# Graph network on one core: the closing step of each layer in five groups, with batch statistics, centred weights and the own edges' messages on GpSimd

## What was changed

`finish` takes five groups of five windows. The mean and the variance come from VectorE's `bn_stats` and `bn_aggr`. The next layer's weights are centred (the column mean is subtracted), so that the product with a row of y equals the product with the row less its mean; the row's scale is applied as ScalarE copies the product out of PSUM. TensorE so transposes the rows before they are normalised, and ScalarE normalises them, window by window, for the store. The transposed rows and products have four buffers each instead of two. The weights are loaded, extended by the logit columns and centred at the start of the edge stage before. GpSimd forms the own edges' messages and adds the bias to them; in the other attention layers it adds the bias to the residual at the end of the edge stage (in "self" it subtracts the ELU's 1 there). The last layer's output is stored group by group.

```diff
+def sum_columns(pe, cst, w_sb, to, formed, summed):
+    pe.wait_ge(formed, 9)
+    for k in range(2):
+        mm = pe.matmul(to[:, 0:NTC], cst[:, C_ONES:C_ONES + P], w_sb[:, k, :], start=(k == 0), stop=(k == 1))
+    mm.then_inc(summed, 1)
+def centre_columns(v, w_sb, sums, summed, centred):
+    v.wait_ge(summed, 1)
+    for k in range(2):
+        v.scalar_tensor_tensor(out=w_sb[:, k, :], in0=sums[:, 0:NTC], scalar=-1.0 / FEAT, in1=w_sb[:, k, :],
+                               op0=ALU.mult, op1=ALU.add).then_inc(centred, 1)
...
 def finish(...):
-        groups = ((0, 9), (9, 17), (17, WINDOWS)) if following else ((0, WINDOWS),)
+        groups = [(i * GROUP, (i + 1) * GROUP) for i in range(GROUPS)]
+        ahead = lambda w: min(WINDOWS, max((group_of(w) + 1) * GROUP, w + 2), w + 3)
...
+        @block.gpsimd
+        def _(gp):
+            if own_edge:
+                gp.wait_ge(own_scaled, 1)
+                for i, (lo, hi) in enumerate(groups):
+                    tg = t[:, lo:hi, :]
+                    gp.tensor_tensor(heads_of(tg), heads_of(nt[:, lo:hi, 0:FEAT]), per_head(m, lo, hi), ALU.mult)\
+                        .then_inc(own_products, 1)
+                    gp.wait_ge(own_products, i + 1)
+                    gp.tensor_tensor(tg, tg, g["bias"][:, :].unsqueeze(1).to_broadcast([P, GROUP, FEAT]), ALU.add)\
+                        .then_inc(own_terms, 1)
...
         @block.scalar
+            def normalise(w):
+                act.wait_ge(scales_ready, group_of(w) + 1)
+                act.activation(x_new[:, w, :], y[:, w, :], ACT.Identity, bias=offset[:, w:w + 1], scale=scale[:, w:w + 1])\
+                    .then_inc(normed, 1)
             def take_h(w):
...
+                    act.wait_ge(normed, w + 1)
+                    act.activation(nt[:, w, :], h_ps[w % TURNED][:, 0:NTC], ACT.Copy, scale=scale[:, w:w + 1]).then_inc(h_taken, 1)
...
+            for i, (lo, hi) in enumerate(groups):
+                if own_edge and i + 1 < GROUPS:
+                    exp(i + 1)
+                for w in range(lo, hi):
+                    while following and done < ahead(w):
+                        take_turned(done)
+                        done += 1
+                    if norm and w == lo:
+                        root(i)
+                    if norm:
+                        normalise(w)
+                    if following:
+                        take_h(w)
...
         @block.vector
+            def messages(i):
...
+                s.done(v.tensor_tensor(heads_of(yg), heads_of(yg), per_head(c, lo, hi), ALU.mult))
+                if not own_edge:
+                    s.settled(v)
+                    v.tensor_tensor(yg, yg, x[:, lo:hi, :], ALU.add).then_inc(y_ready, 1)
+                    return
+                tg = t[:, lo:hi, :]
+                v.wait_ge(own_terms, i + 1)
+                s.settled(v)
+                v.tensor_tensor(yg, yg, tg, ALU.add).then_inc(y_biased, 1)
+            def elu(i):
+                lo, hi = groups[i]
+                yg, tg = y[:, lo:hi, :], t[:, lo:hi, :]
+                v.wait_ge(exps_made, i + 1)
+                if norm:
+                    s.done(v.scalar_tensor_tensor(out=tg, in0=tg, scalar=1.0, in1=x[:, lo:hi, :], op0=ALU.min, op1=ALU.add))
                 else:
+                    s.done(v.tensor_scalar(tg, tg, 1.0, -1.0, ALU.min, ALU.add))
+                s.settled(v)
+                v.scalar_tensor_tensor(out=yg, in0=yg, scalar=0.0, in1=tg, op0=ALU.max, op1=ALU.add).then_inc(y_ready, 1)
+            def variances(i):
+                lo, hi = groups[i]
+                v.wait_ge(y_ready, i + 1)
+                for w in range(lo, hi):
+                    s.done(v.bn_stats(stats[:, w, :], y[:, w, :]))
+                s.settled(v)
+                for w in range(lo, hi):
+                    s.done(v.bn_aggr(moments[:, w, :], stats[:, w, :]))
+                s.settled(v)
+                v.tensor_scalar(scale[:, lo:hi], moments[:, lo:hi, 1], EPS, None, ALU.add).then_inc(variances_made, 1)
...
 def attention_edges(...):
...
+            if kind != "elu":
+                gp.wait_ge(residual_in, 16)
+                gp.wait_ge(bias_in, 16)
+                gp.wait_ge(weights_made, CHUNKS * 2)
+                for lo in range(0, WINDOWS, GROUP):
+                    xg = x[:, lo:lo + GROUP, :]
+                    if kind == "self":
+                        gp.tensor_scalar(xg, xg, -1.0, None, ALU.add).then_inc(residual_made, 1)
+                    else:
+                        gp.tensor_tensor(xg, xg, g["bias"][:, :].unsqueeze(1).to_broadcast([P, GROUP, FEAT]), ALU.add)\
+                            .then_inc(residual_made, 1)
```

More of the change, by code:

```diff
@@ L59 @@
 RING = 5
+TURNED = 4
 HOTS = 2
@@ L739, in take, with relation_edges @@
         return self.loaded
-def relation_edges(nc, tag, cst, d, dram, g, way, acc, xt, other):
+def relation_edges(nc, tag, cst, d, dram, g, way, acc, xt, other, following):
     with ExitStack() as ctx:
@@ L780, in relation_edges @@
             inverse = sb("inverse", [P, WINDOWS])
+            att = sb("att", [P, 2, FEAT])
+            prod = sb("prod", [P, 2, 2, FEAT])
+            w_sb = g["w_sb"]
+            w_in = sem("w_in")
+            w_formed = sem("w_formed")
+            w_summed = sem("w_summed")
+            w_centred = sem("w_centred")
         landed = g["landed"][tag]
@@ L822, in _ @@
                 load_x(sp, 0, i)
+            if not project:
+                load_weights(sp, d, following, w_sb, att, w_in)
             def store(n, tt):
@@ L887, in _ @@
                           start=True, stop=True).then_inc(iota_made, 1)
+                sum_columns(pe, cst, w_sb, loop_ps, w_formed, w_summed)
+                pe.wait_ge(w_centred, 2)
             def unit(n, u):
@@ L1047, in _, with load_weights, logit_weights @@
                     take_tiles(n, tt)
-def logit_weights(v, s, w_sb, att, prod, heads, w_in, count):
-    s.done(v.memset(w_sb[:, :, FEAT:NTC], 0.0))
-    v.wait_ge(w_in, count)
+def load_weights(sp, d, following, w_sb, att, w_in):
+    sp.dma_start(w_sb[:, :, 0:FEAT], d[following["w"]].rearrange("(k p) n -> p k n", p=P)).then_inc(w_in, 16)
+    for i, name in enumerate((following["a_src"], following["a_dst"])):
+        sp.dma_start(att[:, i, :], d[name].rearrange("(a f) -> a f", a=1).to_broadcast([P, FEAT])).then_inc(w_in, 16)
+def logit_weights(v, w_sb, att, prod, heads, w_in, formed):
+    v.wait_ge(w_in, 48)
+    v.memset(w_sb[:, :, FEAT:NTC], 0.0).then_inc(formed, 1)
     for i in range(2):
         for k in range(2):
-            s.done(v.tensor_tensor(prod[:, i, k, :], w_sb[:, k, 0:FEAT], att[:, i, :], ALU.mult))
-    s.settled(v)
+            v.tensor_tensor(prod[:, i, k, :], w_sb[:, k, 0:FEAT], att[:, i, :], ALU.mult).then_inc(formed, 1)
+    v.wait_ge(formed, 5)
     for i in range(2):
         for k in range(2):
-            s.done(v.tensor_reduce(w_sb[:, k, FEAT + 8 * i:FEAT + 8 * i + heads],
-                                   prod[:, i, k, :].rearrange("p (h d) -> p h d", h=heads), AX.X, ALU.add))
-    s.settled(v)
+            v.tensor_reduce(w_sb[:, k, FEAT + 8 * i:FEAT + 8 * i + heads],
+                            prod[:, i, k, :].rearrange("p (h d) -> p h d", h=heads), AX.X, ALU.add).then_inc(formed, 1)
+def sum_columns(pe, cst, w_sb, to, formed, summed):
[8 more added lines that the diff above has]
+                               op0=ALU.mult, op1=ALU.add).then_inc(centred, 1)
 def own_edges(v, s, nt, own):
@@ L1071, in own_edges, with finish @@
     s.settled(v)
-def finish(nc, tag, cst, kind, heads, d, dram, g, rows, acc, nt, x_to, out, following):
+def finish(nc, tag, cst, kind, heads, dram, g, rows, acc, nt, x_to, out, following):
     D = FEAT // heads
+    own_edge = kind in ("self", "elu")
+    norm = kind != "elu"
     with ExitStack() as ctx:
@@ L1080, in sb, with bank @@
             return ctx.enter_context(nc.sbuf_tensor(f"{tag}_{name}", shape, dt))
+        def bank(name):
+            return ctx.enter_context(nc.psum_tensor(f"{tag}_{name}", [P, 512], F32))
         sem = phase_semaphores(nc, tag, ctx)
+        x_new = acc[:, :, 0:FEAT]
         if kind == "relations":
-            t = sb("t", [P, WINDOWS, FEAT])
             sums_f, sums_b = rows
+            y = sums_f[:, :, 0:FEAT]
         else:
@@ L1091, in finish @@
             x = flat[:, REST_AT:REST_AT + WINDOWS * FEAT].rearrange("p (w f) -> p w f", f=FEAT)
-            bias = g["bias"]
-        xt = sb("xt", [P, 2, 2, P]) if following else None
+            y = x_new
+        w_sb = g["w_sb"]
         den = sb("den", [P, 2, WINDOWS * 8])
         m = sb("m", [P, WINDOWS * 4])
-        mean = sb("mean", [P, WINDOWS])
-        var = sb("var", [P, WINDOWS])
-        ps = [ctx.enter_context(nc.psum_tensor(f"{tag}_fin_ps{i}", [P, 512], F32)) for i in range(4)]
@@ L1099, in finish @@
-        vec = sem("vec")
-        to_scalar = sem("to_scalar")
-        from_scalar = sem("from_scalar")
```

(215 more changed lines are left out.)

83 lines of the change are left out of this document (13 added, 70 removed).

## The computation

```python
edge_index = jnp.stack([src, dst])
x = _layernorm(x + _L0_gnn_ref(x, ..., src, dst, edge_type_16, 0, 0), axis=-1)
x = _layernorm(x + _L1_gnn_ref(x, ..., edge_attr_3, edge_index), axis=-1)
x = _layernorm(x + _L2_gnn_ref(x, edge_index, ...), axis=-1)
x = _layernorm(x + _L3_gnn_ref(x, edge_index, ...), axis=-1)

def _layernorm(x, axis=-1, eps=1e-05):
    m = jnp.mean(x, axis=axis, keepdims=True)
    v = jnp.var(x, axis=axis, keepdims=True)
    return (x - m) / jnp.sqrt(v + eps)

def _L3_gnn_ref(x, edge_index, W, a_src, a_dst, bias):
    h = (x @ W.T).reshape(N, H, F)
    alpha = einsum(h[src], a_src) + einsum(h[dst], a_dst)
    alpha = jnp.where(alpha >= 0, alpha, 0.2 * alpha)
    exp_a = jnp.exp(alpha - segment_max(alpha, dst)[dst])
    alpha = exp_a / jnp.maximum(segment_sum(exp_a, dst)[dst], 1e-10)
    return segment_sum(h[src] * alpha[:, :, None], dst) + bias
# gat_conv of layer 2 adds a loop edge to each node: its own message is h[n] times its own weight
```

## Where the time went without the edit

| what | value |
|---|---|
| time, median of 3 runs | 4947.73 us (4944.04 to 4951.72) |
| the profiled execution's own time | 4948.93 us |
| its span | 4947.1 us |
| granted TensorE clock, mean | 0.812 |
| VectorE busy | 3460.2 us (70%) |
| TensorE busy | 3286.3 us (66%) |
| GpSimd busy | 2601.9 us (53%) |
| ScalarE busy | 817.3 us (17%) |

### Profiler output for the unedited kernel

One profiled execution on the slowest core, in us unless ns is written; L12 is line 12 of the kernel. 1 busy time (PEld: TensorE's weight loads), 2 busy tenths in 40 slices (PEclk: granted clock), 3 DMA queues, 4 the chain that ended last, 5 costly groups with the idle time before them and its releaser, 6 DMA issues. The chain is left out here.

```text
span 4947.1 us, 60517 instructions
## 1 busy us (share of the span) xinstructions
PE 3286.3 (66%) x12578; PEld 1945.6 (39%) x12578; DVE 3460.2 (70%) x8208; ACT 817.3 (17%) x1737; POOL 2601.9 (53%) x2668
## 2 busy tenths in 40 slices
PE   7999899996666546767676546565366563365662
PEld 2444455554444334444444323333233332233331
DVE  6688766665555548788877757787477787487777
ACT  2222100003566422122221200000100001100000
POOL 4000277776777526535350077773377770477770
PEclk9999999998888767878787768777678786677776
DMA  5322466666666545535352256564466662466662
GB/s 180 141 99 94 139 205 201 202 197 185 197 194 195 155 125 141 145 99 146 104 135 68 73 174 195 174 194 106 135 184 194 178 186 61 136 194 184 187 179 66
DMA packets 417604, 760.53 MB, mean 154 GB/s; under 512 B 81714, under 2 KB 235765, under 8 KB 417177
## 3 DMA queue, kind: packets, MB, share of 16 engines
q0 software_dynamic: 127872, 354.77, 27.2%
q1 hardware_dynamic: 274820, 349.81, 21.5%
q10 hardware_dynamic: 14610, 52.65, 2.6%
HBM read 576.61 MB, written 180.29 MB: 153 GB/s over the span
## 5 line engine op out<-in xcount | busy, mean ns | idle before, releaser
L708 POOL DMA_INDIRECT rows<-dram_nodes,src_idx x1760 | 1690.1, 960 | 1421.2 <-POOLq L1078 544.6
L1631 PE MATMUL att_sum_ps<-rows,att_onehot 128*128 128x265 f32 (+1 forms) x3520 | 1171.7, 459 | 56.3 <-ACT rows L1673 31.6
L1837 DVE TENSOR_TENSOR acc<-acc,att_sum_ps 128x265 f32 (+1 forms) x1760 | 746.3, 424 | 169.9 <-PE att_sum_ps L1631 131.0
L874 POOL DMA_INDIRECT fwd_rows<-dram_rel_table_f,fwd_idx x440 | 433.1, 984 | 596.6 <-ACTq L745 462.9
L1822 DVE TENSOR_TENSOR rows<-rows,att_weight_ps 128x256 f32<-128x256 f32 x1760 | 716.4, 413 | 13.2 <-ACT att_weight_ps L1671 12.4
L1631 PEld LDWEIGHTS att_sum_ps<-rows,att_onehot 128*128 128x128 f32 x3520 | 598.5, 209 | 315.6 <-DVE rows L1822 119.7
L874 POOL DMA_INDIRECT bwd_rows<-dram_rel_table_b,bwd_idx x440 | 418.8, 952 | 147.7 <-issue 126.4
L922 PE MATMUL bwd_sum_ps<-bwd_rows,bwd_onehot 128*128 128x257 f32 x880 | 297.3, 496 | 206.4 <-DMA bwd_rows<-dram_rel_table_b,bwd_idx 196.2
L1526 PE MATMUL att_sum_ps<-att_nt_part,att_hot_t 128*128 x1320 | 238.0, 186 | 249.8 <-DVE rows L1822 122.6
L322 PE MATMUL group_out_ps<-group_w_f,rel_xt 128*128 128x512 f32 x800 | 372.7, 597 | 0.0
L895 PE MATMUL fwd_out_ps<-w_b,rel_xt 128*128 128x512 f32 x800 | 362.9, 597 | 14.1 <-DVE fwd_rows L977 14.1
(11 more groups left out here) (277 smaller groups left out, 4113.4 us busy)
## 6 DMA issues: line engine op xcount, KB each, us to landing
att_onehot<-dram_hot SPq DMA_DIRECT2D x440, 256.0 KB
att_hot_t<-dram_hot_t SPq DMA_DIRECT2D x440, 128.0 KB
dram_rel_table_f<-rel_stage ACTq DMA_DIRECT2D x100, 512.0 KB, 2.6
dram_rel_table_b<-rel_stage SPq DMA_DIRECT2D x100, 512.0 KB
dram_hot<-bwd_hot SPq DMA_DIRECT2D x110, 256.0 KB
rows<-dram_nodes,src_idx POOLq DMA_INDIRECT x1760, 3.1
dram_hot_t<-bwd_hot_t SPq DMA_DIRECT2D x110, 128.0 KB
rel_xt<-in_x_t SPq DMA_DIRECT2D x75, 128.0 KB, 2.2
```

The source lines that it names most:

```text
L708: gp.indirect_dma_start(out=rows[:, k % 2, t * STEP + j, 0:width], out_offset=None, in_=table, in_offset=bass.IndirectOffsetOnAxis(ap=idx[ ...
L874: gp.indirect_dma_start(out=rows[:, at * STEP + j, 0:FEAT], out_offset=None, in_=table, in_offset=bass.IndirectOffsetOnAxis(ap=idx[:, tile ...
L1631: pe.matmul(sum_ps[j][:, 0:width], onehot[:, t % RING, j, :], rows[:, half, t * STEP + j, 0:width], start=True, stop=True).then_inc(sum_ma ...
L1837: v.tensor_tensor(a, a, sum_ps[j][:, 0:width], ALU.add).then_inc(sum_taken, 1)
```

## Timing with the edit

Run time went down by 2.2%.

The changed kernel takes 4838.23 us (median of 4 runs, 4826.57 to 4846.58), the kernel before beside it 4946.85 us (4 runs, 4944.04 to 4951.72): a ratio of 0.9777, interval 0.9756 to 0.9798. It is 109 us faster. The time lies within the range given, near its slow end: 4800 us, some 148 us less than before, had been the forecast.

A forecast was written before the change was run, and what follows sets the result against it. A serial VectorE chain was taken to bound the closing steps, after which ScalarE, TensorE and stores drain alone. Steps 160 us shorter, about 10 us given back, gave 4800 us, range 4765 to 4845.

The forecast's parts named there:

- the five closing steps: Steps between the stages of edges, overlapping with nothing: forecast at 258 us together against 417.7, so 160 us less.
- their chain on VectorE: In the closing steps: seven to twelve serial passes per node window, to become 5 to 9 us per group on VectorE.
- the first, second and fifth step: Closing steps without own edges, forecast at about 45, 45 and 42 us.
- the stages of edges: Stages between the closing steps: about 10 us given back for weights formed at their start and GpSimd's additions.
- the term for the own-edge steps: Third and fourth closing steps: forecast at 56 and 70 us, against 70.9 and 118.1 before.
- short of 7 us a pass: Own-edge steps: a GpSimd pass over a group above 7 us would bound the second such step and shrink the gain.
- a start of 5 us: Opening of each closing step, counted at 5 us beside a last store of 5 us.
- ScalarE's operations: Closing steps: three operations of 0.39 us per window, about 6 us per group.
- two table loads of 1.28 us: Closing steps where exponentials alternate with roots: two more ScalarE operations of 1.28 us each per group.

## Review

### Why the prediction was right, and by how much it missed

**The main cause.** The kernel became 109 us faster because the five closing steps, beside which nothing else runs, went from 417.7 to 306.5 us. They were bound by a chain of whole passes, nearly all on VectorE, and the change takes more than half of these away: VectorE's busy time in the steps falls from 286.87 to 190.37 us, with the mean, centring, square, variance and scaling passes replaced by batch statistics on VectorE (five windows in 1.73 us) and by activations on ScalarE. With all that, but the old groups of 9, 8 and 8 windows (one of 25 in the last step), the kernel took 4876.83 us: some 70 us of the gain stay. The last step shows the chain by itself: with one group in both kernels, five of its seven VectorE passes of 6.82 us and ScalarE's squares of 5.54 us go, 39.6 us, and 22.4 us of statistics and activations come in; it took 53.6 us instead of 71.0. The other 38 us come from the five groups, which let ScalarE, TensorE and the stores begin sooner and leave less to drain; without them the last step alone lost 14 of the 31 us that it had gained.

**Right: where the time lay, and what bound it.** The prediction placed the gain in the closing steps and their chain on VectorE, and there it was. For the first, second and fifth step it said 45, 45 and 42 us; they took 48.5, 52.6 and 39.8. It put the cost at the stages of edges (weights formed earlier, additions of the residual on GpSimd) at 10 us, and 5.5 us came out, which is within what these stages vary between profiles of equal code. But the five steps were put at 258 us together and took 306.5. The time, 4838.23 us for a forecast of 4800, lies inside the range (4765 to 4845) by 7 us because the range was wide enough for this miss, and not because the sum was right.

**Wrong: the term for the own-edge steps.** It put them at 56 and 70 us, by adding VectorE's own remaining passes and taking GpSimd's for overlapped, short of 7 us a pass. They took 73.0 and 92.6 us, 39.6 us of the 48.5 us missed in the steps. GpSimd's passes were fast enough, 2.33 and 2.88 us; but a pass with two SBUF inputs on VectorE and one on GpSimd exclude each other. Of the 52 us of GpSimd's passes in the two steps some 36 came on top of VectorE's busy time (107.93 us there, and 101.55 in a run with these passes back on VectorE, which holds twenty passes of 1.49 us more), to spare VectorE 30 us. Shown twice. With these passes given back to VectorE the two steps took 59.5 and 80.0 us (26.1 us less), and the kernel 4819.09 us. In the fourth step all of the difference lies ahead of ScalarE's first normalised window, which came 26.0 us after the step's start, and 38.6 us with GpSimd's passes; the prediction had a start of 5 us. And with ten such passes added to each of the two attention steps without own edges, into a region that nothing reads, these grew by 14.3 and 18.1 us, and the kernel to 4874.17 us. So moving the messages to GpSimd was a loss within a change that gained: the third step ended no shorter (73.0 us) than before the change (70.9 us).

**Wrong in size: ScalarE's operations.** The prediction gave three operations per window 0.39 us each, from a plain copy out of PSUM, 6 us per group. The activation that normalises took 0.60 us and the scaled copy 0.49 us, and a group 7.44 us in the first step. Over five groups that is about 7 us more in each step that ScalarE paces. The start, put at 5 us, was larger too: ScalarE normalised the first window 7.5 us after the first step began, and 10.5 us after the second, which took 52.6 us for 45. In the fourth step a group took ScalarE 11.4 us, because between two groups stand two table loads of 1.28 us, which the prediction had, and an exponential of 1.27 us, which it left out; with the messages on VectorE that step took 80.0 us, where 70 had been said. These shares were read from the rows; no run separates them. The Trainium skill, "ScalarE: Activation LUTs", section "What ACT_TABLE_LOAD costs", has an activation at 186 ns and 0.833 ns per element, and 93 ns more for each per-partition operand. By that rule an estimate for 256 columns with scale and bias is 0.585 us, and for 272 columns with a scale 0.506 us: the trace agrees, with 0.60 and 0.49 us.

**What stays open.** How the 70 us divide between the batch statistics, the centred weights (which let TensorE begin before the rows are normalised), the weights formed ahead of the step and the activations was not tried apart; only in the last step, which has no weights, do the rows account for the gain.

### What to carry to other kernels

Before passes are moved from VectorE to GpSimd, look what VectorE will run at that time: here its operations with two SBUF inputs took up to 2.7 us longer beside a GpSimd pass, and so did a pass with one SBUF input and a constant. Beside batch statistics, and beside operations with one operand in PSUM, no such cost was seen. Where steps stand between barriers, price them by their own rows, one engine after the other, with each operation's own form; a copy's time is no price for an activation with per-partition operands. Smaller groups are a gain of their own where several engines and the store follow one another.

### What the runs showed of the hardware

Not all of VectorE's work is held off. The timeline of the fourth step of the kernel after shows statistics that run at full speed beside a GpSimd pass:

```profile
4119.34 4.03 POOL L1208 TENSOR_TENSOR rows<-rows,bias 128x1280 f32<-128x1280 f32 x1
4120.64 1.73 DVE L1365 BATCH_NORM_STATS2 fin_stats<-acc 128x6 f32<-128x256 f32 x5
...
4122.41 0.45 DVE L1368 BATCH_NORM_AGGREGATE fin_moments<-fin_stats 128x2 f32<-128x6 f32 x5
...
4122.89 0.51 DVE L1370 TENSOR_SCALAR fin_scale<-fin_moments 128x5 f32<-128x5 f32 x1
```

Five statistics take 1.73 us here and 1.73 us in the first step, where GpSimd does nothing; the small operation with a constant behind them, 0.17 us elsewhere, ends only as GpSimd's pass does, at 4123.37. A single SBUF input is thus no safe sign. The third step has a whole pass of that kind, once beside GpSimd and once when GpSimd is done:

```profile
3422.79 3.50 DVE L1356 TENSOR_SCALAR rows<-rows 128x1280 f32<-128x1280 f32 x1
...
3446.60 0.83 DVE L1356 TENSOR_SCALAR rows<-rows 128x1280 f32<-128x1280 f32 x1 [1.18 <-ACT rows L1243]
```

At the end of the last stage of edges GpSimd adds the bias to the residual while VectorE works on operands of which one lies in PSUM:

```profile
4779.02 5.74 POOL L1606 TENSOR_TENSOR rows<-rows,bias 128x1280 f32<-128x1280 f32 x2
4779.69 0.42 DVE L1940 TENSOR_TENSOR acc<-acc,att_sum_ps 128x264 f32 x1
...
4780.03 0.41 DVE L1925 TENSOR_TENSOR rows<-rows,att_weight_ps 128x256 f32<-128x256 f32 x1
```

Neither is slowed: 2.87 us a pass for GpSimd, and 0.41 and 0.42 us for VectorE, the same as without GpSimd's passes at 4787 us. There the same kind of addition lengthened none of the operations beside it.
